# Finishing product on VectorE, an earlier start, and unused products in three waits of the expert stage

### Which function is being tuned?

```python
# y: attention output (b, h, t, k); norms over k, their mean per head
out_norm = y / maximum(norms.mean(axis=(0, 2)), 1e-5)
proj = (einsum('bhtk,hkd->bhtd', out_norm, Wo) + bo) * clip(gate, 0, 1)
x = x + ga * proj.sum(axis=1) / H
h = layernorm(x) * (1 + cb) + sb
x_attn = layernorm(h, ln_g, ln_b) @ attn_w + attn_b + h
g = x_attn.reshape(2, 8, 256, 256)                      # two micro batches, 8 experts
u = gelu(einsum('metd,edf->metf', g, w1) + b1)          # 256 -> 1024
v = einsum('metf,efd->metd', u, w2) + b2                # 1024 -> 256
x = x + gb * gelu(v @ next_w + next_b)
```

### Which lines change?

It does four things in the expert stage. The output's product with `GB` moves from GpSimd to VectorE, and the sum after it stays on GpSimd, both halves one after the other ahead of the token sums; GpSimd makes both low parts of `y2` ahead of the second token sum; for the last expert VectorE does product and sum. The start-up has another order: `y` is loaded earlier, the head gates scale `y` in place of the weights, both rows of `row2` are made by a scale per partition instead of a copy by DMA, and the weights that only the gate or the last product needs are split later. VectorE reduces the norms first. TensorE multiplies an identity by the buffer `spare2` into `PA[:, 3, :]` 12, 20 and 14 times (`idle_products`); nobody reads what they write.

```diff
+            sp.dma_start(gates[:, :], d["gate"].partition_broadcast(128)).then_inc(c_ld[1], 16)
             sp.dma_start(hsel[:, :, :], d["head_of"]).then_inc(c_ld[0], 16)
-            sp.dma_start(gates[:, :], d["gate"].partition_broadcast(128)).then_inc(c_ld[1], 16)
+            sp.dma_start(gcol[:, :], d["gate"].unsqueeze(1)).then_inc(c_ld[3], 16)
+            load_x(0, True)
+            sp.dma_start(wsm[:, :, :, :], d["w_small"].rearrange("a (k p) n -> p a k n", p=128)).then_inc(c_ld[4], 16)
             sp.dma_start(bo[:, :], d["bo"]).then_inc(c_ld[2], 16)
-            sp.dma_start(gcol[:, :], d["gate"].unsqueeze(1)).then_inc(c_ld[3], 16)
-            sp.dma_start(wsm[:, :, :, :], d["w_small"].rearrange("a (k p) n -> p a k n", p=128)).then_inc(c_ld[4], 16)
+            sp.dma_start(rowf[:, 1, :], d["next_b"].partition_broadcast(2)).then_inc(c_ld[7], 16)
             sp.dma_start(vec[:, :, :], d["vec"].rearrange("a p f -> p a f")).then_inc(c_ld[5], 16)
-            sp.dma_start(rowf[:, 1, :], d["next_b"].unsqueeze(0)).then_inc(c_ld[7], 16)
-            load_x(0)
+            load_tokens(0)
             load_rows(0)
             load_w(0, 0)
             load_w(0, 1)
             sp.dma_start(eb[:, :, :], d["eb"].rearrange("e p f -> p e f")).then_inc(c_ld[6], 16)
-            sp.wait_ge(row_low, 1)
-            sp.dma_start(row2[1:2, :, :], rowl[:, :, :]).then_inc(row_ld, 16)
             load_x(1)
             load_rows(1)
...
-            def finish(m, qs):
-
-                for q in qs:
+            def finish(m):
+
+                for q in range(2):
                     v = xo[m % 2][:, 2 * q:2 * q + 2, :]
-                    pool.wait_ge(of_s, 2 * m + q + 1)
-                    nc.gpsimd.tensor_tensor(v, v, rows[(m // 2) % 3][:, q, GB, :].unsqueeze(1).to_broadcast([128, 2, C]),
-                                            ALU.mult).then_inc(og_s, 1)
                     pool.wait_ge(og_s, 2 * m + q + 1)
                     nc.gpsimd.tensor_tensor(v, v, x3[m % 4][:, 2 * q:2 * q + 2, :], ALU.add).then_inc(x4_s, 1)
 
...
                         pool.wait_ge(g_high, FT * a + f + 1)
                         nc.gpsimd.tensor_tensor(gl[:, f, :], gf[:, f, :], gh[:, f, :], ALU.subtract).then_inc(g_low, 1)
                 if m is not None and m >= 1:
-                    finish(m - 1, (0,))
+                    finish(m - 1)
                 if e is not None:
                     add_tokens(e, 0)
                 if m is not None:
                     for f in range(FT):
                         pool.wait_ge(y2_out, FT * m + f + 1)
                         nc.gpsimd.tensor_tensor(y2l[:, f, :], y2f[:, f, :], y2h[:, f, :], ALU.subtract).then_inc(y2_low, 1)
-                        if e is not None and f == 0:
-                            add_tokens(e, 1)
-                elif e is not None:
+                if e is not None:
                     add_tokens(e, 1)
                 if e is not None:
                     root_of(2 * e)
-                if m is not None and m >= 1:
-                    finish(m - 1, (1,))
-                if e is not None:
                     root_of(2 * e + 1)
                 if b + 2 < E8:
                     prepare(b + 2)
-                if m == E8 - 1:
-                    finish(m, (0, 1))
...
-            act.wait_ge(c_ld[7], 16)
-            act.wait_ge(bob_s, 1)
-            nc.scalar.activation(row2[0:1, :, :], rowf[:, :, :], ACT.Copy, scale=WS).then_inc(row_high, 1)
-            act.wait_ge(c_ld[4], 16)
-            act.wait_ge(c_ld[5], 16)
-            act.wait_ge(gsel, 3)
-            act.wait_ge(bT_mm, 1)
-            for f in range(FT):
-                nc.scalar.activation(wsm[:, 0, f, :], wsm[:, 0, f, :], ACT.Copy, scale=gsc[:, f:f + 1]).then_inc(cw_sc, 1)
-                nc.scalar.activation(wsm[:, 1, f, :], wsm[:, 1, f, :], ACT.Copy, scale=vec[:, 0, f:f + 1]).then_inc(cw_sc, 1)
-            act.wait_ge(cw_sc, 2 * FT)
-            nc.scalar.activation(wsh[:, :, :, :], wsm[:, :, :, :], ACT.Copy, scale=WS).then_inc(cw_high, 1)
+            def constants():
+
+                act.wait_ge(ones_s, 5)
+                act.wait_ge(c_ld[7], 16)
+                act.wait_ge(bob_s, 1)
+                nc.scalar.activation(rowh[:, :, :], rowf[:, :, :], ACT.Copy, scale=second_row[:, 0:1]).then_inc(row_high, 1)
+                nc.scalar.activation(wsh[:, 2, :, :], wsm[:, 2, :, :], ACT.Copy, scale=WS).then_inc(cw_high, 1)
+                act.wait_ge(vec_s, 1)
+                for f in range(FT):
+                    nc.scalar.activation(wsh[:, 1, f, :], wsm[:, 1, f, :], ACT.Copy, scale=vec_ws[:, f:f + 1]).then_inc(cw_high, 1)
 
             def prepare(e):
 
                 if e == 0:
-                    act.wait_ge(nsel, 3)
+                    act.wait_ge(nsel, 4)
                 act.wait_ge(y_ld[e % 2], 64 * (e // 2 + 1))
                 for f in range(FT):
                     v = yT[e % 2][:, f, :, :]
                     nc.scalar.activation(v, v, ACT.Copy, scale=rsc[:, f:f + 1]).then_inc(y_sc, 1)
-                if e >= 1:
+                if e == 0:
+                    act.wait_ge(c_ld[4], 16)
+                    nc.scalar.activation(wsh[:, 0, :, :], wsm[:, 0, :, :], ACT.Copy, scale=WS).then_inc(cw_high, 1)
+                else:
                     act.wait_ge(z_mm, 2 * e)
                 for f in range(FT):
                     act.wait_ge(y_sc, FT * e + f + 1)
...
                     nc.scalar.activation(Hh[:, s, :], af[:, s % 4, :], ACT.Copy, scale=HS).then_inc(high, 1)
 
             prepare(0)
+            constants()
...
+            dve.wait_ge(gsel, 3)
+            dve.wait_ge(nsel, 3)
+            nc.vector.tensor_tensor(rsc[:, :], rsc[:, :], gsc[:, :], ALU.mult).then_inc(nsel, 1)
+            dve.wait_ge(cw_high, 1)
+            nc.vector.scalar_tensor_tensor(out=wsl[:, 0, :, :], in0=wsm[:, 0, :, :], scalar=WS, in1=wsh[:, 0, :, :],
+                                           op0=ALU.mult, op1=ALU.subtract).then_inc(cw_low, 1)
+            dve.wait_ge(bsum, 1)
+            nc.vector.tensor_copy(rowf[:, 0, :], X[0:2, 1, 0:C]).then_inc(bob_s, 1)
+            dve.wait_ge(row_high, 1)
+            nc.vector.scalar_tensor_tensor(out=row2[:, :, :], in0=rowf[:, :, :], scalar=WS, in1=rowh[:, :, :],
+                                           op0=ALU.mult, op1=ALU.subtract).then_inc(row_low, 1)
             dve.wait_ge(c_ld[5], 16)
-            dve.wait_ge(bT_mm, 1)
-            nc.vector.tensor_tensor(bT[:, :], PW[:, 0, 0:FT], vec[:, 2, :], ALU.add).then_inc(bT_s, 1)
-            dve.wait_ge(row_high, 1)
-            nc.vector.scalar_tensor_tensor(out=rowl[:, :, :], in0=rowf[:, :, :], scalar=WS, in1=row2[0:1, :, :],
-                                           op0=ALU.mult, op1=ALU.subtract).then_inc(row_low, 1)
-            dve.wait_ge(cw_high, 1)
-            nc.vector.scalar_tensor_tensor(out=wsl[:, :, :, :].rearrange("p a k n -> p (a k n)"),
-                                           in0=wsm[:, :, :, :].rearrange("p a k n -> p (a k n)"), scalar=WS,
-                                           in1=wsh[:, :, :, :].rearrange("p a k n -> p (a k n)"),
-                                           op0=ALU.mult, op1=ALU.subtract).then_inc(cw_low, 1)
+            nc.vector.tensor_scalar(vec_ws[:, :], vec[:, 0, :], WS, None, ALU.mult).then_inc(vec_s, 1)
+
+            def constants():
+
+                dve.wait_ge(bT_mm, 1)
+                nc.vector.tensor_tensor(bT[:, :], PW[:, 0, 0:FT], vec[:, 2, :], ALU.add).then_inc(bT_s, 1)
+                dve.wait_ge(vec_s, 1)
+                dve.wait_ge(cw_high, 2 + FT)
+                nc.vector.scalar_tensor_tensor(out=wsl[:, 2, :, :], in0=wsm[:, 2, :, :], scalar=WS, in1=wsh[:, 2, :, :],
+                                               op0=ALU.mult, op1=ALU.subtract).then_inc(cw_low, 1)
+                for f in range(FT):
+                    nc.vector.scalar_tensor_tensor(out=wsl[:, 1, f, :], in0=wsm[:, 1, f, :], scalar=vec_ws[:, f:f + 1],
+                                                   in1=wsh[:, 1, f, :], op0=ALU.mult, op1=ALU.subtract).then_inc(cw_low, 1)
 
             def weights(e, half):
                 for c in range(2):
...
                         dve.wait_ge(w2_mm, FT * a)
                     nc.vector.scalar_tensor_tensor(out=Hl[:, s, :], in0=af[:, s % 4, :], scalar=HS, in1=Hh[:, s, :],
                                                    op0=ALU.mult, op1=ALU.subtract).then_inc(split, 1)
+
+            def gated(m, q):
+
+                v = xo[m % 2][:, 2 * q:2 * q + 2, :]
+                dve.wait_ge(of_s, 2 * m + q + 1)
+                nc.vector.tensor_tensor(v, v, rows[(m // 2) % 3][:, q, GB, :].unsqueeze(1).to_broadcast([128, 2, C]),
+                                        ALU.mult).then_inc(og_s, 1)
 
             def body(b, e, a, m):
                 if a is not None:
...
                     if e >= 4:
                         dve.wait_ge(x4_s, 2 * (e - 3))
```

(76 more changed lines are left out.)

### What did one profiled run look like?

How to read it: one execution, slowest core, us unless ns; L and a number is a source line. 1 busy time by engine, 2 the same in 40 slices (tenths; PEclk the granted TensorE clock), 3 DMA queues, 4 the chain that set the end, 5 groups by cost and what they waited for, 6 DMA issues and landing times. The chain is left out here.

```text
span 2067.0 us, 29571 instructions
## 1 busy us (share of the span) xinstructions
PE 1851.6 (90%) x10317; PEld 752.9 (36%) x10317; DVE 1314.4 (64%) x2607; ACT 1180.1 (57%) x1622; POOL 601.1 (29%) x736
## 2 busy tenths in 40 slices
PE   4789999998879999999999987899999985699998
PEld 3323333322234444444444442233333221354443
DVE  5479888888643553553544524888888771757572
ACT  4268788876742432433323323888888665567663
POOL 5657777662110000000001013111111000354654
PEclk8589999999999999999999996999999996799999
DMA  3344554444260000000000031333433304323310
GB/s 114 62 89 118 133 135 108 121 123 102 95 238 11 11 21 2 21 22 1 22 25 22 21 51 42 52 62 73 72 73 62 62 11 149 113 92 111 124 62 31
DMA packets 119666, 147.92 MB, mean 72 GB/s; under 512 B 19810, under 2 KB 102868, under 8 KB 117460
## 3 DMA queue, kind: packets, MB, share of 16 engines
q1 hardware_dynamic: 119508, 145.79, 27.2%
HBM read 100.34 MB, written 45.14 MB: 70 GB/s over the span
## 5 line engine op out<-in xcount | busy, mean ns | idle before, releaser
L824 DVE TENSOR_REDUCE A_M<-A_SM 128x1 f16<-128x512 f32 x1024 | 657.4, 684 | 154.1 <-PE A_SM L1039 152.0
L590 ACT ACTIVATE A_P<-A_ST 128x1024 f32<-128x1024 f32 x512 | 523.5, 1025 | 146.9 <-PE A_ST L1055 143.8
L1039 PE MATMUL A_SM<-A_KT,A_QS 48*128 48x512 f16 x1024 | 358.7, 405 | 59.6 <-DVE A_M L824 53.4
L1582 PE MATMUL B_PA<-B_Hh,B_wh 128*128 128x512 f16 x1024 | 388.4, 379 | 0.0
L1582 PE MATMUL B_PA<-B_Hl,B_wh 128*128 128x512 f16 x1024 | 388.2, 379 | 0.0
L1501 ACT ACTIVATE B_af<-B_PA,B_sv 128x512 f32<-128x512 f32 x192 | 131.9, 687 | 354.8 <-PE B_PA L1582 354.7
L1055 PE MATMUL A_ST<-A_QS,A_KT 49*128 49x512 f16 x1024 | 304.8, 394 | 7.3 <-DMA A_QS<-A_rows 7.2
L1072 PE MATMUL A_AV<-A_P,A_V 128*32 128x512 f32 x2048 | 283.7, 627 | 4.6 <-ACT A_P L590 4.0
L1039 PEld LDWEIGHTS A_SM<-A_KT,A_QS 48*128 48x128 f16 x1024 | 85.1, 94 | 451.6 <-DVE A_M L824 383.0
L1545 DVE TENSOR_SCALAR B_Hh<-B_af 128x512 f16<-128x512 f32 x128 | 58.4, 456 | 281.4 <-ACT B_af L1501 281.4
L1296 POOL TENSOR_TENSOR B_hl<-B_hf,B_hh 128x512 f16<-128x512 f32 x14 | 16.2, 1156 | 519.2 <-ACT B_hh L1312 519.2
(11 more groups left out here) (346 smaller groups left out, 3191.3 us busy)
## 6 DMA issues: line engine op xcount, KB each, us to landing
D_w_st<-in_we_dram SPq DMA_DIRECT2D x16, 1024.0 KB, 5.0
qk<-A_tr SPq DMA_DIRECT2D x58, 256.0 KB, 2.4
A_KT<-qk SPq DMA_DIRECT2D x96, 128.0 KB, 4.5
A_QS<-qk SPq DMA_DIRECT2D x96, 128.0 KB, 5.0
A_w_st<-in_w_ffn_dram SPq DMA_DIRECT2D x32, 352.0 KB, 3.3
A_QS<-A_rows SPq DMA_DIRECT2D x512, 0.5 KB
w_hi<-A_f_hi SPq DMA_DIRECT2D x32, 176.0 KB, 3.4
w_lo<-A_f_lo SPq DMA_DIRECT2D x32, 176.0 KB, 3.5
```

What stands on the lines that cost most here:

```text
L590: nc.scalar.activation(P[:, st, 2 * pair:2 * pair + 2, :], ST[:, u % 2, :, :], ACT.Exp, scale=1.0 / math.sqrt(HD)).then_inc(exp_s, 1)
L824: nc.vector.tensor_reduce(M[G % 2][:, o:o + 1], SM[:, n % 2, :], AX, ALU.max, negate=True).then_inc(max_s, 1)
L1039: nc.tensor.matmul(SM[:, n % 2, :], QS[b % 2][r, 2 * g + pair, tt * 128:tt * 128 + 128], KT[b % 2][r, 2 * g + pair, :], start=True, stop=T ...
L1582: ins = nc.tensor.matmul(out, a, c, start=start and kt == 0 and n_ == 0, stop=stop and kt == kts[-1] and n_ == len(ops) - 1)
```

### How long did it take before?

| what | value |
|---|---|
| time, median of 3 runs | 2069.05 us (2066.65 to 2069.82) |
| profiled execution, its own time | 2068.8 us |
| its span in the profile | 2067.0 us |
| TensorE busy over the span | 90% |
| VectorE, ScalarE, GpSimd busy | 64%, 57%, 29% |
| granted clock of TensorE, whole span | 0.944 |
| first projection of the expert stage begins | 1749.07 us |
| second token sums (GpSimd) of experts 0 to 7 begin | 1756.8, 1783.9, 1819.0, 1852.8, 1888.6, 1924.4, 1960.2, 1996.0 us |

### What happened to the run time?

New time over old: 0.9957, so close to no change.

Over nine runs of each kernel the median went from 2066.65 to 2052.91 us, 13.7 us down. The ratio of the two kernels is 0.9957 with a 95% interval of 0.9936 to 0.9977: faster by 8.9 us, between 4.8 and 13.2. The runs of one kernel spread widely here (2060.2 to 2072.7 us before, 2048.5 to 2063.9 after), so the ratio with its interval is the figure to go by. The code ahead of the expert stage is the same in all kernels of this document, but in their eight profiled runs the stage began anywhere from 1717.8 to 1730.5 us. So the effects are measured inside the stage: from its first GpSimd instruction (1730.47 us before, 1724.21 after) to the end of the span. By that measure the stage took 336.5 us before and 323.6 after: -12.9 us in the two profiled runs.

The account below looks back on a forecast made before the run. The prediction took a chain of small steps on TensorE, VectorE and GpSimd to set the end of the 337 us expert stage. Its terms, -5 -3 -4.5 -1.2 = -13.7 us, gave 2055.4 us, range 2049 to 2062.

Parts of the forecast that it names:

- Start: Stage's start: rows made in place without the 7.50 us DMA, first projection 3 to 5 us earlier: -5 us.
- Clock: Gate products and transposes before them: unused products lift the clock; -3 us counted of 4.3.
- Middle: Five experts: D_ht step -2.0 us each, second token sum about 1.1 us later, net -0.9 each: -4.5 us.
- End: End of the stage: GpSimd's 1.26 us operations become two VectorE ones of about 0.7 us: -1.2 us.

### Why was the prediction right in its sum, and where it missed?

The prediction was 2055.4 us, made of four terms that add to -13.7 us. The stage became 12.9 us shorter in the profiles, the whole kernel 8.9 us faster (4.8 to 13.2) by the ratio, so that 13.7 is just outside the interval, and the median 2052.91 us lies in the range of 2049 to 2062. That the profiles come so near the sum is in part luck: two misses in the start cancel, the clock gave 2.6 us in this one profile and would have given almost nothing in another, and a larger middle makes up for an end that gained nothing.

The main cause of the outcome is two gains of about equal size. One is the new order at the stage's start: in the kernel before, TensorE waited for a 7.50 us DMA that put one row into another partition. The change writes both rows in place and has `y` ready earlier, and expert 0's second token sum came 4.8 us earlier. With the unused products taken out as well it came 6.1 and 6.2 us earlier, so this gain is the new order's own. In the profile before the change the low part of `y` was ready only 2.2 us before the DMA ended, so removing the DMA alone could give at most that; no run takes the two apart. The old start-up also varies: in a second profile with it, taken with only the finishing changed, the DMA took 9.13 us, and that sum came 1.7 us later than in the first. The other is that GpSimd's finishing operations no longer run beside VectorE's step on D_ht: that step fell from 3.66 to 1.67 us for five experts. With the finishing alone put into the kernel before, the stretch from expert 2's sum to expert 7's gate went from 200.18 to 193.96 us, as in the full change (194.00).

Point by point:

- **Start (-5 us foretold).** I had said that the projection begins 3 to 5 us earlier and ends at a higher clock. It began only 2.0 us earlier (16.6 against 18.6 us from the stage's start), as the twelve unused products ran at half clock until it began; it ran wholly at full clock. The two misses cancel: -4.8 us.
- **Clock (-3 us foretold).** This is the step that failed. I had reasoned that unused products lift the clock and so shorten the gate's twelve products by 2.5 us. In the profile of the change they did take 2.75 us in place of 5.30, and the piece from expert 0 to 1 was 2.6 us shorter. But in two other profiled runs with the same start-up they took 5.28 us (finishing as before) and 4.44 us (product on GpSimd), since the clock fell at another moment. Without any unused products expert 1's second token sum began at 46.5 and 47.1 us, with them at 46.0, 47.0 and 48.3 us. They hold the projection up by about 4 us and give back about as much: their worth can't be told from zero. Timed, the kernel without them had a ratio of 0.9925 (0.9894 to 0.9956) and the change 0.9957 (0.9936 to 0.9977), which doesn't speak for them either. Even with the pauses ahead of the transposes filled by 36 and 25 products and the clock at 1.00 from the projection past the gate, that sum came at 46.2 us.
- **Middle (-4.5 us foretold, -6.2 measured).** The mechanism was right, the size of one term off. The collision's 1.99 us per expert was read rightly. I had priced GpSimd's new order, which delays the second token sum, at 1.1 us; it was 0.73 us (1.50 against 0.77 us after VectorE's operation). The periods say the same: from expert 2 to 3, where nothing collided before, the period grew from 33.81 to 34.56 us, and five times 1.99 less 0.75 is 6.2. I had also said that the products on VectorE fall into its waits. They do, but the second one stands behind VectorE's scaling of the first half, and GpSimd waited 1.78 us for it on the chain. GpSimd came 0.8 us late to the second token sum there, so without the 1.78 us wait ahead of it the price would be gone: an estimate from these two numbers, as no run moved that product. With the product put back on GpSimd in the new place D_ht still took 1.67 us, while the period was 35.12 us, against 34.57 with the product on VectorE and 35.80 before. So the new place ends the collision and gives 0.68 us per expert, and the move to VectorE 0.55 (one profile).
- **End (-1.2 us foretold).** From the last activation to the end of the span it took 6.04 in place of 7.18 us, -1.1 us. What I had not counted is that TensorE's clock was at half for all of the last projection. Its four groups of six products took about 1.4 us each, where before they took 0.76, 1.10, 1.39 and 1.06 us. This is 1.5 us of the 1.8 by which the piece from expert 7's gate to the last activation grew; the other 0.3 lie in the wait for GpSimd ahead of expert 6's last product. So from the gate on the kernel was 0.7 us slower, not 1.2 faster. In a run without unused products the clock was full throughout the last projection, and from expert 7's gate to the end it took 45.5 us, against 48.5 in the profile of the change and 47.9 before. The eight profiles had anything from none to all four groups at half clock there. I take it as chance of the single run; these profiles show no cause.

On the collision the Trainium skill's page "SBUF — State Buffer", section "Who interferes with whom", says that a VectorE instruction with two inputs in SBUF contends with a GpSimd instruction that reads SBUF, and that the order of issue decides which of the two blocks. The runs agree: D_ht, with SBUF inputs, began 0.08 us after GpSimd's product and was stretched by 1.99 us beside two operations of GpSimd (1.26 and 1.33 us), VectorE's new product took 1.24 us beside GpSimd's low part and 0.68 us by itself, and VectorE's scaling of the projection, which reads one of its inputs from PSUM, kept its 0.69 us beside GpSimd's low parts. On the clock its page "TensorE: Matmul & The Clock Gate", section "What's actually happening", says that "the default state is throttled, and activity releases the throttle". The stretches agree: 0.50 while the first unused products ran, 1.00 after them, 0.50 again from a pause of 3.4 us on, and 1.00 from the projection past the gate once that pause and the next were filled.

### What carries over to other kernels?

When an operation of an idle engine runs beside a critical one of VectorE, compare the critical one's time with and without it in the same profile: 3.66 against 1.67 us told the gross gain ahead of the run. Then follow what is queued behind the moved operation on its own engine, because its delay is the price, and it can be read from one start-to-start distance. Unused products for the clock are to be judged by several profiles, as one alone can show their best case, and they cost real time where the work could start before they end: here the first projection began about 4 us after its row was ready.

### What did the runs show that I had not expected?

Three profiled runs with the same start-up code and the same 12, 20 and 14 unused products had three different clocks: it fell to 0.50 for the first time at about 27, 28 and 37 us from the stage's start, and the twelve gate products took 2.75, 4.44 and 5.28 us.

The stages ahead of the change, with identical code, ended 12.7 us apart over eight profiled runs (1717.8 to 1730.5 us). This is as much as the whole effect, and is the likely reason that the ratio's interval is wide while pieces inside the stage repeat to some hundredths of a microsecond (193.96, 194.00 and 194.05 us from expert 2's sum to expert 7's gate in three kernels with the new finishing).
